# Image values spread by transfers and projected a period ahead, in a fused embedding, attention and mixture kernel

### Which function is being tuned?

```python
def _L0_attn_ref(hidden_states, Wq, bq, Wk, bk, Wv, bv, alphas):
    ...
    q = split_heads(hidden_states @ Wq.T + bq)
    k = split_heads(hidden_states @ Wk.T + bk)
    v = split_heads(hidden_states @ Wv.T + bv)
    scores = jnp.einsum('bhid,bhjd->bhij', q, k) / jnp.sqrt(jnp.asarray(HEAD_DIM, hidden_states.dtype))
    scores = scores + _chebyshev_bias(alphas, s, hidden_states.dtype)[None]
    probs = jax.nn.softmax(scores, axis=-1)
    ctx = jnp.einsum('bhij,bhjd->bhid', probs, v)
    return ctx.transpose(0, 2, 1, 3).reshape(b, s, HIDDEN)

def _L0_ffn_ref(x, shared_gate, shared_up, shared_down, routed_gate, routed_up, routed_down, router_w, routing_bias):
    ...
    shared_out = _expert(x, shared_gate, shared_up, shared_down)
    routing_probs = jax.nn.sigmoid(x @ router_w + routing_bias)
    scores, indices = jax.lax.top_k(routing_probs, K)
    scores = scores / scores.sum(axis=-1, keepdims=True)
    ...
    combined = jnp.einsum('ebsh,bse->bsh', out_e, combine_w)
    return shared_out + combined

h = _L0_tok_ref(x, L0_tok_conv_w, L0_tok_conv_b, L0_tok_pos_table)
h = jnp.concatenate([h, _L0_txt_ref(x_txt, L0_txt_weight)], axis=1)
h = h + _L0_attn_ref(_layernorm(h, axis=-1), ...)
h = h + _L0_ffn_ref(_layernorm(h, axis=-1), ...)
```

### What does the change do?

- The picking products and the copies that followed them are gone. ScalarE copies the projected image values to `v_all` with the heads reordered; SyncE issues four transfers to a DRAM scratch and four back into `v_img`.
- The projection of the image values of group g + 1 is made at the end of group g, after its last gate and up projection (for group 0 among the patch projections), and no longer in step 10 of the maxima.
- Text values 0 and 1 are projected in steps 9 and 10 of the maxima, value 2 behind step 11; the maxima are turned behind this third one; value 3 follows.
- Behind the turn stand six units of the down projection and not four; two units fewer stand among the steps of the scores by key.
- In the last group the units go round six banks of PSUM and not two.

```diff
--- before.py
+++ after.py
@@ -115,7 +115,6 @@
...
         v_img = sb("v_img", [P, NB, QUADS, P])
-        pick = sb("pick", [P, NB, 32])
         mx = sb("mx", [P, P])
@@ -171,7 +170,7 @@
...
         x1i_done = count("x1i_done", 1)
-        v_img_mm, v_img_done = count("v_img_mm", 1), count("v_img_done", 4)
+        v_stored, v_img_in = count("v_stored", 16 * NB), count("v_img_in", 16 * 4)
         s1_txt, max_txt = count("s1_txt", NB * QUADS), count("max_txt", NB * QUADS)
@@ -186,6 +185,7 @@
         nm_d = nc.dram_tensor("neg_max_scratch", (2, NB, HEADS, S), BF16).ap()
+        v_d = nc.dram_tensor("image_values_scratch", (IMG, 4, NB, QUADS * HD), F32).ap()
         img_d = nc.dram_tensor("img_scratch", (G, IMGS, D), F32).ap()
@@ -193,7 +193,7 @@
...
         CONV_BANK = [4, 5, 0, 1, 2, 3, 4, 5]
-        V_BANK = [6, 4, 6, 4]
+        V_BANK = [6, 7, 6, 7]
         CTX_BANK = [6, 6, 6, 6, 6]
@@ -205,7 +205,7 @@
...
                     7: [("x2", 3)], 8: [("x2", 4)], 9: [("qk", 0), ("qk", 1)], 10: [("qk", 2), ("qk", 3)],
-                    11: [("qk", 4), ("qk", 5)], 13: [("router", 0)], 15: [("logits", 0), ("gates", 0)]}.get(j, [])
+                    11: [("qk", 4), ("qk", 5)], 13: [("router", 0)], 15: [("logits", 0), ("gates", 0)], 17: [("vals", 0)]}.get(j, [])
         def among_maxima(s):
@@ -224,19 +224,21 @@
         FIRST = 2 * T
-        WITH_VALUES = FIRST + 4
+        WITH_VALUES = FIRST + 6
         IMG_ROWS_AT = {2: (0, 1), 7: (2, 3)}
-        SLOT = [1, 3, 5, 10]
+        SLOT = [1, 10]
+
+        TAIL_BANKS = [6, 7, 3, 4, 2, 5]
         def unit(u, tail=False):
             v = u % FIRST
-            if u < FIRST:
+            if u < FIRST and not tail:
                 bank = 6 + v % 2
             elif tail:
-                bank = 2 + v % 2
+                bank = TAIL_BANKS[u % 6]
             else:
-                bank = [2, 3, 2, 7, 7, 7, 7, 7, 0, 1][v]
+                bank = [2, 3, 2, 3, 4, 2, 7, 7, 0, 1][v]
             if u < FIRST:
@@ -354,6 +356,19 @@
...
                     sp.dma_start(q_stack[MAX0:P, :, PAD * b:PAD * b + S], nm_d[:, b]).then_inc(nm_in[b].handle, 16)
+
+            def spread_image_values(n):
+
+                v_all_done.wait(sp, n)
+                if n:
+                    v_img_in.wait(sp, n - 1)
+                for b in range(NB):
+                    sp.dma_start(v_d[:, :, b], v_all[IMG * b:IMG * (b + 1)].rearrange("s (q c) -> s q c", q=4)
+                                 ).then_inc(v_stored.handle, 16)
+                v_stored.wait(sp, n)
+                for q in range(4):
+                    sp.dma_start(v_img[32 * q:32 * q + IMG, :, :, 32 * q:32 * q + HD].rearrange("s b t d -> s (b t) d"),
+                                 v_d[:, q].rearrange("s b (t d) -> s (b t) d", d=HD)).then_inc(v_img_in.handle, 16)
             def store_out(n):
@@ -388,11 +403,11 @@
...
             sp.dma_start(r_bias[:], a["r_bias"]).then_inc(late_loaded, 16)
-            sp.dma_start(pick[:], a["pick"]).then_inc(late_loaded, 16)
             for n in range(1, G):
...
             exchange_first()
+            spread_image_values(0)
             load_late_weights()
@@ -407,6 +422,7 @@
...
                     exchange(g + 1)
+                    spread_image_values(g + 1)
@@ -460,7 +476,7 @@
...
             low_parts(0)
-            pool.wait_ge(late_loaded, 16 * 3)
+            pool.wait_ge(late_loaded, 16 * 2)
             def low_weights(i):
@@ -601,15 +617,18 @@
             def img_values(g):
                 added.wait(act, g, 0)
+                if g:
+                    v_stored.wait(act, g - 1)
                 v_mm.wait(act, g, 1)
-                nc.scalar.activation(v_all, ps[0:IMGS, 7, 0:D], ACT.Copy).then_inc(v_all_done.handle, 1)
+                nc.scalar.activation(v_all.rearrange("p (q t d) -> p q t d", q=4, d=HD),
+                                     ps[0:IMGS, 7, 0:D].rearrange("p (t q d) -> p q t d", q=4, d=HD), ACT.Copy).then_inc(v_all_done.handle, 1)
             def group(g, first=False, left=1):
...
                 if first:
+                    img_values(0)
                     for n in range(1, G):
                         keep_image(n)
-                img_values(g)
                 if first:
@@ -645,6 +664,8 @@
...
                             copy_logits(g)
+                        if what == "vals" and left:
+                            img_values(g + 1)
                         if what == "x1" and left:
@@ -728,15 +749,6 @@
-            def values(g):
-
-                v_img_mm.wait(dve, g)
-                for i in range(4):
-                    q = slice(32 * i, 32 * i + 32)
-                    v.tensor_copy(v_img[q, :, :, 32 * i:32 * i + HD],
-                                  ps[q, 7, 0:D].rearrange("p (b t d) -> p b t d", b=NB, d=HD)
-                                  ).then_inc(v_img_done.handle, 1)
-
             def maxima_txt(g, s):
@@ -766,6 +778,8 @@
...
                 ct_done.wait(dve, g, t + 1)
+                if t == 0:
+                    v_stored.wait(dve, g)
                 v.reciprocal(rsum[:], c[:, :, HD]).then_inc(ct_recip.handle, 1)
@@ -905,7 +919,7 @@
-            dve.wait_ge(late_loaded, 16 * 3)
+            dve.wait_ge(late_loaded, 16 * 2)
             def group(g, first=False, left=1):
@@ -920,8 +934,7 @@
...
                 neg_low(g)
-                values(g)
-                for i in range(4):
+                for i in range(WITH_VALUES - FIRST):
                     if left and i == 2:
@@ -1030,24 +1043,18 @@
             def values_all(g):
                 x1i_done.wait(pe, g)
+                if g == 0:
+                    pe.wait_ge(w_split, 2)
+                    qk_sub.wait(pe, 0)
                 split_mm(ps[0:IMGS, 7, 0:D], slice(C_V, C_V + D), lambda k: x1i[:, k], True).then_inc(v_mm.handle, 1)
             def values(g, b):
+                if b == 1:
+                    v_all_done.wait(pe, g)
                 if b >= 2:
...
                          ).then_inc(v_mm.handle, 1)
-
-            def pick_img_values(g):
-
-                v_all_done.wait(pe, g)
-                for i in range(4):
-                    for b in range(NB):
-                        c = QUADS * HD * b
-                        ins = mm(ps[32 * i:32 * i + 32, 7, c:c + QUADS * HD].rearrange("p (t d) -> p t d", d=HD),
-                                 pick[0:IMGS, b], v_all.rearrange("p (t q d) -> p q t d", q=4, d=HD)[:, i],
-                                 start=True, stop=True)
-                ins.then_inc(v_img_mm.handle, 1)
             def scores_txt(left, right, rows, b, t, bank):
@@ -1089,7 +1096,7 @@
...
                 if s == 1 and g:
-                    comb_done.wait(pe, g - 1, FIRST + 2)
+                    comb_done.wait(pe, g - 1, FIRST + 5)
                 if s >= 2:
@@ -1185,8 +1192,12 @@
...
                     hid_done.wait(pe, n)
-                if u >= 2:
-                    comb_done.wait(pe, n, u if WITH_VALUES <= u < E * T - 2 and not tail else u - 1)
+                if tail and u in (2, 4):
+                    hid_done.wait(pe, n, 2 * EC - 2 if u == 2 else 2 * EC - 1)
+                if tail and u >= 6:
+                    comb_done.wait(pe, n, u - 5)
+                if u >= 2 and not tail:
+                    comb_done.wait(pe, n, u if u == E * T - 3 and not tail else u - 1)
                 for c in range(CH):
@@ -1208,6 +1219,8 @@
...
                 conv(n)
+                if n == 3:
+                    values_all(0)
             pe.wait_ge(tables_in, 16 * 4)
@@ -1224,29 +1237,21 @@
...
                         down(g - 1, s + 1)
-                    if first and s == 10:
-                        pe.wait_ge(w_split, 2)
-                    if not first and s == 10:
-                        comb_done.wait(pe, g - 1, FIRST)
-                    if s == 10:
-                        values_all(g)
-                values(g, 0)
-                max_img.wait(pe, g, 3)
-                values(g, 1)
+                    if s >= 9 and s < 11:
+                        if not first:
+                            comb_done.wait(pe, g - 1, s)
+                        values(g, s - 9)
+                values(g, 2)
                 max_txt.wait(pe, g)
...
                 nc.tensor.transpose(ps[:, 5, 0:P], mx[:], ident[:]).then_inc(mt_done.handle, 1)
-                if first:
-                    pe.wait_ge(late_loaded, 16 * 3)
-                pick_img_values(g)
-                for i in range(4):
-                    if i < 2:
-                        values(g, i + 2)
-                    if i == 3:
-                        v_img_done.wait(pe, g)
+                for i in range(WITH_VALUES - FIRST):
+                    if i == 0:
+                        values(g, 3)
                     if not first:
...
                 v_txt_done.wait(pe, g)
+                v_img_in.wait(pe, g)
                 def event(what, i):
@@ -1257,6 +1262,8 @@
...
                         turn_logits(g)
```

(10 more changed lines are left out.)

### What did one profiled run look like?

The page is one execution under the profiler, slowest core; times in us unless marked ns, Lnnn a source line. Parts: engine busy times, 40 slices in busy tenths (PEclk is TensorE's granted clock), DMA queues, the critical chain, the costliest instruction groups (busy, mean ns, idle before and its releaser), DMA issues.

```text
span 768.4 us, 17106 instructions
## 1 busy us (share of the span) xinstructions
PE 735.7 (96%) x6548; PEld 654.1 (85%) x6548; DVE 494.8 (64%) x1503; ACT 313.5 (41%) x722; POOL 129.7 (17%) x178
## 2 busy tenths in 40 slices
PE   3888999999999999999999999999999999999988
PEld 1675799979998799978998799978999699987987
DVE  6555864878476863869457773868548783758433
ACT  2415562164523563154522554145621645235320
POOL 2234220310212120311203111201203102101000
PEclk8687999999999999999999999999999999999999
DMA  7780022100401013000311004000221004000000
GB/s 233 208 283 9 2 69 87 26 11 21 140 20 25 25 55 101 24 8 26 107 48 30 23 7 153 22 9 26 82 74 26 14 14 151 4 5 27 1 1 24
DMA packets 37932, 42.68 MB, mean 56 GB/s; under 512 B 9287, under 2 KB 34967, under 8 KB 37661
## 3 DMA queue, kind: packets, MB, share of 16 engines
q1 hardware_dynamic: 35403, 37.46, 16.0%
q0 software_dynamic: 1536, 3.15, 1.5%
q10 hardware_dynamic: 912, 0.98, 0.4%
HBM read 13.25 MB, written 4.73 MB: 23 GB/s over the span
## 4 chain that ended last, share of the span: by engine, by line
PE 75%; DVE 17%; issue 3%; DMA 2%; POOL 1%; ACT 1%; SPq 0%; ACTq 0%; DVEq 0%; POOLq 0%
PE ps L998 42%; PE ps L1191 12%; DVE mx L744 6%; PE ps L1099 4%; PE ps L1113 3%; PE ps L1120 3%; DVE mx L751 2%; PE ps L1015 2%; PE ps L1064 2%; PE ps L1008 2%; DVE h L846 2%; PE ps L1130 1%; DVE h L841 1%; PE ps L1056 1%; PE ps L1016 1%
## 5 line engine op out<-in xcount | busy, mean ns | idle before, releaser
L998 PE MATMUL ps<-x2t,w_hi 128*128 128x356 f32 (+1 forms) x1152 | 280.5, 309 | 0.0
L998 PE MATMUL ps<-x2t,w_lo 128*128 128x256 f32 (+1 forms) x768 | 223.9, 303 | 0.0
L998 PEld LDWEIGHTS ps<-x2t,w_hi 128*128 128x128 f32 x1152 | 197.3, 188 | 0.2
L1191 PE MATMUL ps<-w_down,hid 128*128 128x192 f32 (+1 forms) x960 | 183.1, 334 | 1.9 <-DVE h L841 1.9
L830 DVE TENSOR_TENSOR hid<-sg,ps 128x256 f32<-128x256 f32 (+1 forms) x192 | 90.8, 473 | 131.4 <-PE ps L998 110.0
L1191 PEld LDWEIGHTS ps<-w_down,hid 128*128 128x128 f32 (+1 forms) x960 | 154.1, 187 | 5.7 <-DVE h L841 2.2
L998 PEld LDWEIGHTS ps<-x2t,w_lo 128*128 128x128 f32 x768 | 144.3, 188 | 0.0
L566 ACT ACTIVATE sg<-ps 128x256 f32<-128x256 f32 (+1 forms) x192 | 81.3, 424 | 123.7 <-PE ps L998 119.2
L744 DVE TENSOR_REDUCE mx<-ps 128x4 f32<-128x612 f32 x96 | 73.8, 787 | 9.1 <-PE ps L1056 9.0
L846 DVE SCALAR_TENSOR_TENSOR h<-ps,rt,h 128x192 f32<-128x192 f32 (+1 forms) x120 | 49.8, 415 | 33.4 <-PE ps L1191 31.7
L535 ACT ACTIVATE hid<-ps 128x459 f32<-128x459 f32 x96 | 53.2, 554 | 31.8 <-PE ps L1099 22.5
(11 more groups left out here) (130 smaller groups left out, 978.4 us busy)
## 6 DMA issues: line engine op xcount, KB each, us to landing
q_stack<-qk_parts SPq DMA_DIRECT2D x48, 160.0 KB, 2.7
k_stack<-qk_parts SPq DMA_DIRECT2D x45, 160.0 KB, 2.8
q_stack<-qk_parts SPq DMA_DIRECT2D x48, 80.0 KB, 2.1
hid<-in_w_split SPq DMA_DIRECT2D x8, 458.0 KB, 4.7
k_stack<-qk_parts SPq DMA_DIRECT2D x42, 80.0 KB, 2.0
out<-h SPq DMA_DIRECT2D x8, 384.0 KB
hid<-in_patches SPq DMA_DIRECT2D x4, 300.0 KB, 9.5
w_down<-in_w_down SPq DMA_DIRECT2D x1, 1152.0 KB, 8.2
```

What stands on the lines that cost most here:

```text
L998: ins = mm(out, l, r, start=(i == 0), stop=(i == 4))
L1191: ins = mm(ps[0:n_tok(t), bank, 0:D], hid[:, CH * e + c, tok_cols(t)], w_down[:, CH * e + c], start=(c == 0), stop=(c == CH - 1))
```

### How fast was the old version?

| | |
|---|---|
| median of three runs | 767.83 us |
| profiled execution | 770.18 us, span 768.4 us |
| TensorE busy | 735.7 us (96%) |
| VectorE busy | 494.8 us (64%) |
| ScalarE busy | 313.5 us (41%) |
| chain of waits: share of TensorE, VectorE, transfers | 75%, 17%, 2% |
| granted clock of TensorE, 745.2 to 750.2 us | 0.66 |
| granted clock of TensorE, 750.2 to 765.0 us | 1.00 |

### What did the forecast say?

TensorE was taken to bound the kernel almost everywhere. From 767.8 us, 6.9 us net over groups 0 to 7 and 3.9 us in the last group's units were subtracted, giving 757.0 us, between 753.5 and 762.0.

### What happened to the run time?

Run time went down by 1.4%.

The kernel after takes 756.85 us (median of four runs, 755.88 to 757.52); the kernel before took 767.92 us in the median of its four (767.32 to 769.24). The ratio is 0.9857 with a 95% interval of 0.9841 to 0.9874: 11.1 us less by the medians.

The account below looks back on a forecast made before the run.

Parts of the forecast that it names:

- The range and the direction: Whole kernel: 757.0 us, between 753.5 and 762.0; faster by over 0.2% with chance 0.93, within 0.2% 0.03, slower 0.04.
- the hole would hardly change: Middle group, turned maxima to first scores by key: six units plus one value projection, 6.4 us, fill a 6.6 us hole.
- the two units leaving the scores by key save 0.8 us each: Steps of scores by key: 2.10 us with a unit, 1.30 without; two units leaving save 1.6 to 1.7 us a group.
- the projection of the image values costs 0.57 us: End of the group before, ahead of maxima that VectorE paces: the moved projection adds 0.57 us.
- group 0 loses about 1.4 us: Group 0: about 1.4 us lost, since its hole waits for transfers anyway.
- six banks of PSUM in the last group give 3.9 us: Last group's units: TensorE runs six units ahead, removing 1.92 us idle and the late clock's loss, 3.9 us in all.
- the eight new transfers a group could land late: DRAM round trip: values or maxima land 2.5 us late in seven groups, giving 774.5 us; held unlikely.

### Why was the prediction right, and where its terms were not?

The main cause of the measured 11.1 us is this. In each of the seven groups behind the first, TensorE has a hole of some 6.5 us between the turn of the maxima and the first scores by key, in which the negated maxima go to DRAM and back. Before, 1.1 us of picking products and a second projection of text values helped to fill it. The change took both out and put two more units of the down projection in, which thereby left the scores by key, a stage in which TensorE hardly waits: the hole stayed at 6.6 us and that stage shrank by 2.07 us a group. Both halves are needed. By the traces, groups 1 to 7 took 611.3 us before and 600.2 us after; with the work of the picks put back 608.9 us, and with the picks gone but the two units back among the scores by key 613.0 us, since TensorE then stood up to the landing of the negated maxima, 1.6 us in a middle group. The whole kernel took 765.6 and 771.7 us with these two, 756.9 us with neither. The second part of the gain is 3.87 us in the units behind the last group.

- The range and the direction: 757.0 us forecast, 756.85 measured. That it is so close is in part luck. The traces show 12.8 us where the sum has 10.8: its terms erred both ways, by up to 2.9 us. The medians show 11.1; the profiled execution of before was itself 2.3 us above its median.
- That the hole would hardly change when six units and one value projection fill it: right, 6.42 to 6.58 us. It was argued from its length and the units' sum of 6.4 us. The hole that was read is the one of seven in which TensorE waited for the transfers before, 0.27 us; the six others ended without a wait. That the transfers are the floor was shown only by the kernel with four units in the hole, whose holes were 5.94 to 6.80 us, all ended by a wait for the negated maxima.
- That the two units leaving the scores by key save 0.8 us each: the mechanism is right, the size is the term that was off most. This stage shrank by 2.07 us a group (17.64 to 15.58), 14.5 us in seven, where 11.6 were forecast. The first unit's step lost 0.85 us (2.10 to 1.25). The second unit stood in a step with the turn of the contexts: 2.43 us before, 1.41 after, so it cost 1.02. A third step, two later, fell from 1.55 to 1.24 us: there VectorE had the unit's combination ahead of the copies of the contexts that TensorE waited for, 0.24 us. A step elsewhere grew by 0.11. The estimate read one step and used it for both units.
- That the projection of the image values costs 0.57 us at the end of the group before, ahead of maxima paced by VectorE: wrong in place, and in size: 3.4 us for six groups by that price, where the two stages grew by 2.7. It stands behind the 18th of 24 gate and up projections, holds TensorE for 0.45 us, and lengthens that stage by 0.37 us in the six groups that have it after group 0 (2.25 us in sum). The maxima took 0.06 us longer a group (0.45 in sum).
- That group 0 loses about 1.4 us because its hole waits for transfers anyway: this step failed in its mechanism. It lost 2.15 us, and chiefly because the hole itself grew, which the forecast did not have. Its turn came 1.67 us earlier, but its hole grew from 6.28 to 9.49 us; its gate and up projections took 0.84 us longer, its scores by key 0.23 less. The transfers of the image values stand ahead of the weights that are loaded late and of the images, the last of which was issued 3.95 us later than before, and SyncE, which issues the transfers, waited 3.4 us for the stored images before it could store the negated maxima. With that wait moved behind the store, the hole fell to 6.05 us and the kernel took 754.6 us, 2.3 less.
- That six banks of PSUM in the last group give 3.9 us, half idle time and half a late clock: right, 3.87 us in the trace, and with the six banks alone put into the kernel before too. That kernel's time fell by 1.9 to 4.1 us. Before, after the idle 1.9 us the granted clock was 0.66 over 5 us; with the six banks it was 1.00 throughout. The Trainium skill says in "TensorE: Matmul & The Clock Gate", What's actually happening, that the array is held at 1.2 GHz by default and that its own activity releases it; the trace of before agrees: behind the pause the clock was 0.50 from 747 to 749 us, and 1.00 from 751 us on while TensorE worked.
- That the eight new transfers a group could land late, for 774.5 us: only group 0 shows anything of it. In a middle group their issues end at 390.0 us, and the scores by key, at which the image values have to be there, start at 415.7 us without a wait, some 26 us later, though the packets under 512 B grew from 9287 to 22391. The Trainium skill, "DMA: Bandwidth & Descriptors", Anatomy of one DMA, puts the fixed cost of a transfer issued by GpSimd at about 2 us, most of it the receipt of the last write. The transfers here are issued by SyncE; in group 0 the stores of the image values landed 2.3 us after the issue of the last of them began, which is near that.

It stays open where the executions of one kernel differ. They spread over some 2 us, only one of each has a trace, and so the 12.8 us between the two spans and the 11.1 us between the medians can't be brought together stage by stage. Why the round trip of the negated maxima differs by up to 0.9 us between the groups of one execution is open too.

### What carries over to other kernels?

Where the busiest engine bridges the latency of a round trip, its filler has little price of its own: taking some 1.9 us of it out (the picks and a value projection) shortened the hole here by 0.28 us, and more was gained only when work from a dense stage was moved in. So plan both as one change, and price the moved work where it leaves. Price it from every step that it leaves (they gave 0.85, 1.02 and 0.31 us here), with what it does on the other engines. Before transfers are added to an issuing engine, look for the waits that engine does between its issues: such a wait delays whatever comes next in its program, here by 3.4 us.

### What did the runs show of the hardware?

- The 32 instructions of the picks (100 x 32 weights, 48 columns, float32) took 1.06 us but lengthened the stage by 1.25 us: 0.17 us more lay in front of the first of them, behind a transpose.
- The round trip of the negated maxima, turn to first scores, took 5.94 to 6.80 us for the same instructions in groups 1 to 7 of one execution, that of the kernel with two units moved back.
- About 13,000 more packets in 64 new transfers raised the queue's share of the transfer engines' time only from 16.0% to 17.5%, and no stage of groups 1 to 7 grew by more than 0.4 us a group.
